# Feed-forward work in finer pieces, dealt to the attention steps by a running account

## The diff under test

Pieces of O, G, U and D become two matmuls (0.5 units) instead of a whole product of eight (O) or four matmuls, and a transpose counts 0.45. Each step is granted 1.8 units (2.0 after the loop), what is left over or overdrawn goes into the next step, at most 0.4 of it, and a piece may overdraw by 0.25. The first half of the down projection of tile 3, 7 and 11 is moved ahead of the gates of tile 4, 8 and 12. The limit under which a step splits its scores goes from 1.5 to 1.9.

```diff
-COST = {"O": 2.0, "G": 1.0, "U": 1.0, "D": 1.0, "AT": 0.3, "XT": 0.2, "PT": 0.2, "WS": 0.2}
-PARTS = {"G": 2, "U": 2, "D": 8}
-ROOM = 2.45
+COST = {"O": 0.5, "G": 0.5, "U": 0.5, "D": 0.5, "AT": 0.45, "XT": 0.45, "PT": 0.45, "WS": 0.2}
+PARTS = {"O": 4, "G": 4, "U": 4, "D": 16}
+RATE, RATE_END = 1.8, 2.0
...
     for t in range(NT + 1):
+        downs = [[("D", t - 1, h, part) for part in range(16)] if t else [] for h in range(2)]
+        turn = [("XT", t + 1, h) for h in range(2)] if (t + 1) % 4 and t + 1 < NT else []
+        lag = t % 4 == 0 and 0 < t < NT
+        if lag:
+            stream += downs[0]
+            downs[0] = []
         if t < NT:
-            stream += [(kind, t, ib, half) for ib in range(NIB) for kind in "GU" for half in range(2)]
-        downs = [[("D", t - 1, h, part) for part in range(8)] if t else [] for h in range(2)]
-        if (t + 1) % 4 and t + 1 < NT:
-            downs[0][2:2] = [("XT", t + 1, 0)]
-            downs[0][5:5] = [("XT", t + 1, 1)]
-        stream += downs[0]
+            stream += [(kind, t, ib, part) for ib in range(NIB) for kind in "GU" for part in range(4)]
+        first = downs[0] or downs[1][:4]
+        for h, key in enumerate(turn):
+            stream += first[h * len(first) // 2:(h + 1) * len(first) // 2] + [key]
+        if not turn:
+            stream += first
+        rest = downs[1][4:] if lag else downs[1]
         for q in range(8):
             stream += [("PT", t, q)] if t < NT else []
-            stream += downs[1][q:q + 1]
+            stream += rest[q * len(rest) // 8:(q + 1) * len(rest) // 8]
...
-        if pick is None:
-            s, used = s + 1, 0.0
-            continue
-        if used + COST[pick[0][0]] > ROOM or (pick[0][0] in "GUD" and used + COST[pick[0][0]] > 2.45):
-            s, used = s + 1, 0.0
+        if pick is None or COST[pick[0][0]] > room + 0.25:
+            s, room = s + 1, min(room, 0.4) + (RATE if s < NSTEP else RATE_END)
             continue
...
-        used += COST[key[0]]
+        room -= COST[key[0]]
...
             if s + 1 < NSTEP:
-                if sum(COST[k[0]] for k in todo) < 1.5:
+                if sum(COST[k[0]] for k in todo) < 1.9:
                     scores(s + 1, True, todo)
                     continue
                 scores(s + 1)
```

More of the change, by code:

```diff
@@ L154, in _schedule @@
     turns, sums = [("AT", dd) for dd in range(NQT * NDUO)], [("WS", 1)]
-    outs = [("O", t, h) for t in range(NT) for h in range(2)]
+    outs = [("O", t, h, part) for t in range(NT) for h in range(2) for part in range(4)]
     lead = [("XT", t, h) for t in range(0, NT, 4) for h in range(2)]
@@ L183, in due @@
         if kind == "O":
-            if key[2]:
+            if key[2] or key[3]:
                 return 0
@@ L198, in due @@
         return 0
-    s, used = 0, 0.0
+    s, room = 0, RATE
     lines = (turns, sums, outs, lead, stream)
@@ L541, in wd_step @@
             p = q - NWD
-            return part_at[("D", p // 8, p % 8 // 4, 2 * (p % 4) + 1)] + 1
+            return part_at[("D", p // 8, p % 8 // 4, 4 * (p % 4) + 3)] + 1
         def moves(s):
@@ L828, in gate_up @@
         def gate_up(key):
-            kind, c, ib, half = key
-            b = take(key[:3]) if half == 0 else fb(key[:3])
-            if kind == "G" and half == 0 and ib == 0:
+            kind, c, ib, part = key
+            b = take(key[:3]) if part == 0 else fb(key[:3])
+            if kind == "G" and part == 0 and ib == 0:
                 if c == 0:
@@ L835, in gate_up @@
             w = wgr if kind == "G" else wur
-            for kc in range(4 * half, 4 * half + 4):
+            for kc in range(2 * part, 2 * part + 2):
                 ins = t.matmul(b, xq[:, 128 * kc:128 * (kc + 1)], w[:, INNER * kc + 512 * ib:INNER * kc + 512 * (ib + 1)],
                                start=(kc == 0), stop=(kc == 7))
-            if half:
+            if part == 3:
                 ins.then_inc(sm("g_mm" if kind == "G" else "u_mm"), 1)
@@ L844, in down @@
             b = take(key[:3]) if part == 0 else fb(key[:3])
-            q = 8 * c + 4 * h + part // 2
-            if part % 2 == 0:
+            q = 8 * c + 4 * h + part // 4
+            if part % 4 == 0:
                 t.wait_ge(sm(f"wd_in{q % NWD}"), 16 * (q // NWD + 1))
@@ L849, in down @@
                 t.wait_ge(sm("pt_set"), NIB * (c + 1))
-            for ic in range(4 * part, 4 * part + 4):
+            for ic in range(2 * part, 2 * part + 2):
                 ins = t.matmul(b, pT[c % 2][:, 128 * ic:128 * (ic + 1)], wds[q % NWD][:, 512 * (ic % 8):512 * (ic % 8 + 1)],
                                start=(ic == 0), stop=(ic == NIC - 1))
-            if part % 2:
+            if part % 4 == 3:
                 ins.then_inc(sm("wd_mm"), 1)
@@ L873, in piece @@
             elif kind == "O":
-                c, h = key[1], key[2]
-                b = take(key)
+                c, h, part = key[1], key[2], key[3]
+                b = take(key[:3]) if part == 0 else fb(key[:3])
                 t.wait_ge(sm("w_used"), 52)
                 t.wait_ge(sm("attn_set"), NDUO * (c // 4 + 1))
-                for kc in range(NCH):
+                for kc in range(2 * part, 2 * part + 2):
                     ins = t.matmul(b, attnq[kc][:, 128 * (c % 4):128 * (c % 4 + 1)],
                                    wob[:, 1024 * kc + 512 * h:1024 * kc + 512 * (h + 1)], start=(kc == 0), stop=(kc == 7))
-                ins.then_inc(sm("o_mm"), 1)
+                if part == 3:
+                    ins.then_inc(sm("o_mm"), 1)
             elif kind == "XT":
@@ L1026, in act_program @@
             for key in fill.get(s - 1, []):
-                if key[0] == "G" and key[3] == 1:
+                if key[0] == "G" and key[3] == 3:
                     tangent(key[1], key[2])
@@ L1381, in evacuate @@
             kind = key[0]
-            if kind == "U" and key[3] == 1:
+            if kind == "U" and key[3] == 3:
                 product(key[1], key[2])
@@ L1385, in evacuate @@
                     scales_p(key[1])
-            elif kind == "D" and key[3] == 7:
+            elif kind == "D" and key[3] == 15:
                 residual2(key[1], key[2])
-            elif kind == "O":
+            elif kind == "O" and key[3] == 3:
                 residual1(key[1], key[2])
```

## What the kernel has to compute

```python
mod = (_silu(L0_c) @ L0_wmod).reshape(8, 6, 1, -1)          # sa, ca, ga, sb, cb, gb
h = _layernorm(x) * (1 + ca) + sa
probs = softmax(q @ k.T * 32 ** -0.5)                       # 32 maps of 2048 x 2048
w = probs[:, :, 0] - lam * probs[:, :, 1]                   # 16 heads
attn = w @ v; attn = attn * rsqrt(mean(attn ** 2) + 1e-5) * subln_g * (1 - LAMBDA_INIT)
x = x + ga * (attn @ Wo)
h = _layernorm(x) * (1 + cb) + sb
bit = lambda a, w: act_quant(a) @ weight_quant(w).T         # 127 levels by row; -1, 0, 1
x = x + gb * bit(silu(bit(h, w_gate)) * bit(h, w_up), w_down)   # inner size 4096
```

## The kernel as it stood

| | before |
|---|---|
| time, median of 3 runs | 2144.92 us (2144.51 to 2151.89) |
| the profiled execution's own time | 2148.5 us |
| its span, slowest core (core 1) | 2147.4 us |
| mean granted TensorE clock, core 1 | 0.843 |
| busy share of the span: PE, DVE, ACT, POOL | 83%, 56%, 62%, 18% |
| chain that ended last: PE, DVE, DMA, issue, ACT | 50%, 15%, 13%, 11%, 5% |

### One profiled run, no edit

The page is one execution under the profiler, slowest core; times in us unless marked ns, Lnnn a source line. Parts: engine busy times, 40 slices in busy tenths (PEclk is TensorE's granted clock), DMA queues, the critical chain, the costliest instruction groups (busy, mean ns, idle before and its releaser), DMA issues.

```text
span 2147.4 us, 43147 instructions; the slowest of 8 cores (2128.9 to 2147.4 us)
## 1 busy us (share of the span) xinstructions
PE 1791.5 (83%) x15432; PEld 906.9 (42%) x15432; DVE 1202.7 (56%) x1938; ACT 1327.0 (62%) x1398; POOL 382.7 (18%) x427
## 2 busy tenths in 40 slices
PE   2787775999877778889898989988898899869997
PEld 1332222454444434444444444444444444434443
DVE  4646577587767655454425555542454554336774
ACT  3544455888887666677787667778676677721110
POOL 1014454244335200001011011001111010010000
PEclk8899898555555888999869999995899999869999
DMA  9969886577999320423410413423123422302224
GB/s 183 194 163 260 242 247 204 170 236 234 276 282 295 122 66 26 121 67 95 124 38 26 124 55 95 124 77 86 26 62 88 124 70 80 124 1 89 89 89 147
DMA packets 107776, 280.15 MB, mean 130 GB/s; under 512 B 11825, under 2 KB 40754, under 8 KB 99122
## 3 DMA queue, kind: packets, MB, share of 16 engines
q1 hardware_dynamic: 71682, 149.46, 24.3%
q0 software_dynamic: 35888, 127.93, 21.8%
HBM read 271.00 MB, written 25.23 MB: 138 GB/s over the span
## 4 chain that ended last, share of the span: by engine, by line
PE 50%; DVE 15%; DMA 13%; issue 11%; ACT 5%; POOL 4%; DVEq 1%; another core or an unknown queue 1%; SPq 0%; ACTq 0%; POOLq 0%
PE pvz L823 9%; PE pm L837 8%; PE pv L837 8%; PE pb L803 6%; PE pm L851 5%; ACT eB L1012 3%; DMA qd<-qo 3%; DMA wfp<-wd 3%; PE pb L837 3%; DMA wds<-wdq 2%; PE pb L809 2%; DMA wB<-wmod 2%; DVE nrm L1229 1%; POOL yr L634 1%; PE pv L851 1%
## 5 line engine op out<-in xcount | busy, mean ns | idle before, releaser
L1010 ACT ACTIVATE eA<-pb,mneg 128x1024 bf16<-128x1024 f32 x512 | 570.6, 1115 | 363.9 <-PE pb L804 355.9
L1012 ACT ACTIVATE eB<-pb,mneg 128x1024 bf16<-128x1024 f32 x512 | 566.9, 1107 | 15.2 <-PE pb L810 15.0
L823 PEld LDWEIGHTS pvz<-vv,eA 128*128 128x128 bf16 x4096 | 208.1, 110 | 217.5 <-issue 164.9
L823 PE MATMUL pvz<-vv,eA 128*128 128x65 bf16 x4096 | 252.0, 214 | 57.3 <-DVE nrm L1229 54.6
L803 PE MATMUL pb<-qq,kk 32*128 32x512 bf16 x512 | 238.1, 465 | 37.1 <-ACT eA L1010 10.5
L809 PE MATMUL pb<-qq,kk 32*128 32x512 bf16 x512 | 238.4, 466 | 35.4 <-ACT eB L1012 35.2
L823 PE MATMUL pvz<-vv,eB 128*128 128x65 bf16 x4096 | 253.5, 214 | 0.0
L810 PE MATMUL pb<-qq,kk 32*128 32x512 bf16 x512 | 242.4, 473 | 0.0
L804 PE MATMUL pb<-qq,kk 32*128 32x512 bf16 x512 | 241.9, 472 | 0.0
L622 POOL TENSOR_TENSOR dif<-nrm 128x256 f32<-128x256 f32 x64 | 62.0, 969 | 943.5 <-DVE nrm L1229 943.5
L823 PEld LDWEIGHTS pvz<-vv,eB 128*128 128x128 bf16 x4096 | 201.7, 112 | 0.0
(11 more groups left out here) (233 smaller groups left out, 2759.7 us busy)
## 6 DMA issues: line engine op xcount, KB each, us to landing
wds<-wdq SPq DMA_DIRECT2D x128, 512.0 KB, 4.3
wfp<-wd POOLq DMA_DIRECT2D x32, 1024.0 KB, 9.0
vv<-vd SPq DMA_DIRECT2D x64, 260.0 KB, 4.4
xt<-wg POOLq DMA_DIRECT2D x16, 1024.0 KB, 11.4
xt<-wu POOLq DMA_DIRECT2D x16, 1024.0 KB, 7.1
kk<-kd SPq DMA_DIRECT2D x128, 128.0 KB, 2.8
wfp<-wg POOLq DMA_DIRECT2D x16, 1024.0 KB, 7.0
wfp<-wu POOLq DMA_DIRECT2D x16, 1024.0 KB, 6.5
```

Source lines behind the costliest of these rows:

```text
L823: ins = t.matmul(pvz[:, o:o + VW], e[:, 512 * h + 128 * c:512 * h + 128 * (c + 1)], va, start=(j == 0 and h == 0 and c == 0), stop=(j == 7 ...
L1010: s_.activation(eA[s % 2][:], pb0[:], AF.Exp, scale=float(SCAL), bias=mneg[:, 2 * p:2 * p + 1]).then_inc(sm("exp_a"), 1)
L1012: s_.activation(eB[s % 2][:], pb1[:], AF.Exp, scale=float(SCAL), bias=mneg[:, 2 * p + 1:2 * p + 2]).then_inc(sm("exp_b"), 1)
```

## Timing with the edit

The kernel now needs 1.9% more time.

| | before | after |
|---|---|---|
| time, median | 2146.57 us (4 runs) | 2190.16 us (4 runs) |
| ratio to before | | 1.0186 (95% interval 1.016 to 1.0212), 1.9% slower |
| span of the slowest core | 2147.4 us | 2190.6 us (core 6) |
| mean granted clock of that core | 0.843 | 0.875 |
| last exponential of the loop ends | 1893.2 us | 1934.6 us |

In one of the four executions after (2249.13 us) cores 0 to 3 ran at a lower granted clock; medians count such executions, ratios and profiles here leave them out.

A forecast was written before the change was run, and what follows sets the result against it. The prediction took the scores-exponentials-scores chain, 2.80 us a step, to bound full attention steps. Quarters of 128 x 2.80 plus 12 for splits and 25 to 30 extras lose 10 to 20 us together, the tail saves 7: 2153 us, range 2108 to 2190.

The forecast's parts named there:

- The chain of a full step: Attention loop, scores ahead of the pieces: scores, two exponentials, next scores take 2.80 us, so three pieces instead of four save nothing.
- the price of a split step: Attention loop: second scores start after the pieces, the next unsplit step waits 1.79 us from there, about 3.3 us in all.
- the pattern of 4, 3, 4, 3, 4 pieces: Attention loop after the change: the order of pieces per step, about 2.93 us a step on average.
- the three loaded quarters: Attention loop stretches carrying feed-forward work, 128 steps each: 395 to 400 us a quarter after, losing 10 to 20 us together.
- The quarter before: Attention loop, old kernel: 104 steps at 2.81 us plus 24 at 2.1, 343 us of 392 measured, leaving 49 us extras.
- The other waits: Attention loop: extras a quarter, such as normalisation waits and attention transposes, go from 49 us to 25 to 30.
- The tail: After the attention loop: 247 us, TensorE 0.95 busy once it runs, loses half a down projection, 7 us.
- The lighter pace: Attention loop, rival from the experiments: 1.8 units a step itself costs; 2180 us or more with the old limit; no chance given.
- finer pieces: Attention loop, rival from the experiments: finer pieces and their bank waits cost; about 2185 us with the old limit; no chance given.

## Looking back

### Why the prediction had the right side and too small a size

The forecast was 2153 us, from 2108 to 2190, with slower as the likeliest side. The kernel takes 2190.16 us, 43.6 more than before, at the very edge of that range and 37 above the forecast. Slower had 0.42 against 0.36 for faster, so the side was a close call.

- **The main cause.** The limit under which a step splits its scores went from 1.5 to 1.9, which caught the steps of three pieces that the new account deals out. In such a step the second score pair stands behind three pieces, the second exponential starts late, and the unsplit step that follows waits for it: 99.7 us of waits at 144 places, where the kernel before has 3.1 at 7. With the limit put back alone the kernel took 2142.12 us, 48 us less; with the limit kept and the second score pair behind the first piece it took 2108.66 us, 81 us less. The latter changes neither the number of split steps nor the work in them. The sum of these waits is not itself the price: with the limit put back 70.7 us of them are left, since a three-piece step is then shorter than its chain and waits for its end.
- **The chain of a full step held.** The prediction read 0.54 + 2.12 + 0.14 = 2.80 us from scores to next scores, and said that three pieces in place of four save nothing when the scores come first. With the old limit a step of three pieces took 2.80 us, 0.52 of it waiting.
- **The term that was too small: the price of a split step.** It was put at about 3.3 us, with 0.2 us for a score pair on its own (an estimate that no row showed) and 0.43 for a piece. It measured 3.47: a pair on its own takes 0.32 us, the same as all four score products together, and the three pieces take 1.40 and not 1.29. A full and a split step take 6.11 us together and not 5.92, and the pattern of 4, 3, 4, 3, 4 pieces (2 x 6.11 + 2.81)/5 = 3.01 us a step instead of 2.93. By the kernel's own list there are 123 such pairs; 0.19 us each is 23 us of the 37 that were missing. With them the forecast of 10 to 20 us more in the three loaded quarters becomes 33 to 43, and they took 39.7 us more. Of the other 14 us, 9 are in the tail and 2 ahead of step 128.
- **The Trainium skill on the score products.** The page "TensorE: Matmul & The Clock Gate", Part 3 on packing small matmuls, says that matmuls in different row groups of the array run at the same time, starting a few ns apart. By that rule a split halves the packing and pays for the scores twice. The trace agrees: the four start within 0.01 us and hold TensorE for 0.33 us, and two alone hold it for 0.32.
- **The quarter before was right by luck.** The prediction took 392 us for a quarter; its two boundaries are 126 steps apart, and 128 steps take 397.0. It priced the 24 steps without feed-forward work at 2.1 us, with ScalarE setting a pace near 2.0. They take 2.31 us on the average: about every second one is 2.54, as ScalarE waits 0.42 us for scores. The two errors of 5 us cancel, so that the 49 us left for all other waits and extras are right. In the first loaded quarter, which took 414.2 us before, they were more.
- **The other waits were sized about right.** The prediction took them from 49 us a quarter to 25 to 30. The middle quarter took 414.4 us; less 128 steps of 2.80 us and 21 us for its 42 pairs of a full and a split step (0.51 us over two full steps each) some 35 are left. In the last quarter, of 127 steps here, the same sum gives 53 before and 24 after.
- **The tail: a step that failed.** Half a down projection was to leave it, 7 us of 247. It went from 254.2 to 256.0 us. By the kernel's list the moved half stands in steps 514 to 517 and beyond, still behind the last step of the loop, as the account of 1.8 units is late with everything ahead of it; 227 units are left after step 511, 224 before. The number of units is not all that sets the tail: with the same 227 it took 258.3 us with the limit put back, and 264.9 with the second score pair early.
- **Rivals.** The lighter pace and finer pieces are not what made the kernel slower: with the old limit the rest of the change is at 0.9962 of before. The pace does cost: with the old limit and 2.0 units the kernel took 2115.4 us, some 25 us less than with 1.8, and 10 of them are in the tail. Splits as such cost too, 0.27 us on a full step: with every step split the changed kernel took 2217.25 us and the kernel before 2208.49.
- **Left open.** The last quarter grew by only 2.8 us, the middle one by 17.4, with the same wait for the second exponential (35.3 and 35.2 us) and nearly the same sum of all of TensorE's waits (60 and 63 us). Most of the difference is in TensorE's busy time, 337.9 us at a granted clock of 0.99 in the last and 350.1 at 0.96 in the middle. Why the clock was lower for longer in the middle is not shown. The second pair early together with 2.0 units a step was not measured, nor what the moved half of the down projection does by itself.

### What to carry to other kernels

A step of a software pipeline in which one engine alternates with another has a floor by its longest chain, and a little less work in it is worth nothing while the chain is as long. Work put between two products of one step delays the consumer of the second, and the next step pays when it waits for both; put in only as much as the first consumer's duration hides, here one piece and not three (two were not measured). A threshold that chooses an order has to be looked at again whenever the sizes it is compared with change.

### What the runs showed that was not expected

- Two score products of 32 rows on their own hold TensorE for 0.32 us, four of them in different row groups 0.33 us, so splitting a set of four doubled its cost. With every step split, a full step took 3.07 us, against 2.80 unsplit and 2.64 where nothing waited; beside the second pair's 0.32 us, its eight matmuls between the pairs took 1.84 us and not 1.73.
- The normalisation waits of the kernel before, 39.0 us at 37 places, fell to 4.5 us in the changed kernel and stayed at 7.5 with the old limit, where the wait for the second exponential takes 70.7. With 2.0 units a step they were 16.1. They were expected to return with the unsplit order, and did not.
- For the 24 steps of a quarter without feed-forward work the kernel before ran at a granted clock of 0.50, the lower level of 1.2 GHz, and its steps alternate between 2.02 and 2.54 us. In the longer ones ScalarE waits for the scores, so TensorE at this clock is part of what sets their pace:

```profile
1072.89 1.11 ACT L1010 ACTIVATE eA<-pb,mneg 128x1024 bf16<-128x1024 f32 x1
...
1075.43 1.11 ACT L1010 ACTIVATE eA<-pb,mneg 128x1024 bf16<-128x1024 f32 x1 [0.42 <-PE pb L804]
...
1077.45 1.11 ACT L1010 ACTIVATE eA<-pb,mneg 128x1024 bf16<-128x1024 f32 x1
```

- The mean clock rose from 0.843 to 0.875 in a kernel that is slower.
